# Low parts of the down weights made by VectorE straight from PSUM, more index buffers, and a new order of the five queues

## The chip, the cores and the metric

One Trainium2 chip, all 8 of its cores. Each core runs the same program on its own half of one of four sequences and no core talks to another. The metric is the device time of one execution in microseconds, which is that of the slowest core. Times from a profile are us from the first instruction of the core (its span).

## The reference

`x` is (4, 512, 512) in float32. Three sublayers, each `x + f(layernorm(x))`:

```python
# 1 linear attention: 16 query heads on 8 key/value heads of 32, rotary, features from a random matrix
q, k, v = h @ Wq.T + bq, h @ Wk.T + bk, h @ Wv.T + bv
q, k = rotary(q), rotary(k)
p = (t / norm(t)) @ R.T                                 # for t = q and t = k
qp, kp = concat(sin p, cos p) / sqrt(32)
kv = einsum('bhsf,bhsd->bsfd', kp, v); out = einsum('bhsf,bsfd->bhsd', qp, kv) @ Wo.T + bo
# 2 two int8 SmoothQuant linears with the per-sequence weights side (512 x 512) and ctx (512 x 256)
h = quant_linear(h, side); a = silu(h[:, :256]) * h[:, 256:]; out = quant_linear(a, ctx)
# 3 FFN whose weights are a table of 16 values picked by integer indices
gate, up = h @ lut[gate_idx].T, h @ lut[up_idx].T      # 1376 x 512 indices each
out = (silu(gate) * up) @ lut[down_idx].T              # 512 x 1376 indices
```

## The kernel before

The kernel writes each engine's program as one string of letters, `MERGE`; a letter is a step kind of the table `STEPS`, and its n-th occurrence is that step's n-th instance (`order`, `streams`). All waits are on semaphores inside the steps, so a string sets only what stands ahead of what in one engine's queue. SP issues nearly all DMAs in its string's order; ScalarE issues the spills.

**The FFN weights are decoded on the chip.** The 16-value table is looked up by TensorE. The indices come in 33 chunks of 128 x 512 (22 of gate and up in turn, then 11 of down). Chunk k goes: SP loads the int32 indices (`index`, letter A, `load_idx`) into one of two buffers `idx_raw`; ScalarE turns them into bytes (`compact`, B) and spills them to DRAM (`spill`, C on ScalarE); SP reads them back replicated to all quarters of the partitions (`replicate`, C on SP) into one of four `idx_rep`; VectorE makes four feature tiles by an exclusive or (`features`, D) into a ring of eight; TensorE multiplies each feature tile with the split table, eight matmuls of 128 x 512 on four groups of columns (`decode`, D on PE), into PSUM bank `cb[k % 2]`. So there are 132 D steps on VectorE and 132 on PE.

**High and low parts.** All weights are used as a sum of two float16 numbers. ScalarE copies the bank to the high part (`high`, E). TensorE then subtracts that high part from the same PSUM bank with one matmul of a negative unit matrix, `minus_id` (`remainder`, F), and ScalarE copies what is left to the low part (`low`, G). The first decode step of chunk k+2 waits for the low part of chunk k, since it writes the same bank:

```python
if m == 0 and b >= 2:
    pe.wait_ge(weight_lo, b - 1)
```

**The rest.** ScalarE and VectorE split wqkv into high and low (`weights`, v), one quarter of rows for each of four SP loads (`w_load`, b). For each of four token tiles TensorE makes q, k, v (`qkv`, I); GpSimd multiplies by the sines (`turned`, N), adds (`sum`, O) and takes an inverse root for the norms (`length`, M); VectorE does the cosines, the norm and a transpose (`rot`, P); then projection, sine, score, mask and mix (Q, R, S, T, U, V, W) and the split of the result (`o_high` X, `o_low` Y). The v rows make a round trip through DRAM (`v_spill` l, four DMAs, and `v_fill` m, both on SP) ahead of each mix. Four `wo` steps (Z) and four `x1` steps (0) end the attention. The quantized linears run over peaks, factors, scaling, maxima, rounding, transposes and products, mostly on VectorE, with D steps of later chunks between. The FFN proper (`gate` ~, `up` d, `down` e on PE) waits for the last `u_split` (>); each gate or up step is 12 matmuls of 256 columns, each down step 6 of 512, and the remaining D steps stand between them.

## Time and profile before

| | |
|---|---|
| median of 3 runs | 220.03 us (217.93 to 223.21) |
| the profiled execution's own time | 220.19 us |
| span of its slowest core (core 3) | 218.3 us |
| spans of its other cores | 217.2, 209.3, 217.4, 216.6, 215.7, 216.3, 215.9 us (cores 0, 1, 2, 4 to 7) |
| busy on the page: PE, VectorE, ScalarE, GpSimd | 86%, 68%, 51%, 28% of the span |
| moved by DMA | 29.99 MB, mean 138 GB/s |

The profiled execution took 1.9 us more than its longest span. A busy share is a mean over stages; what bounds a stage is read from that stage. Rows below that name no core are of core 3.

### The profile page before, as it was taken

How to read it: one execution, taken by the hardware profiler on the slowest of the kernel's cores; microseconds unless marked ns; L12 is line 12 of the kernel's file. 1: busy time of each engine (PE TensorE's matmuls, PEld its weight loads, DVE VectorE, ACT ScalarE, POOL GpSimd, SP SyncE). 2: the span in 40 equal slices, each digit the busy share in tenths (PEclk: the TensorE clock that was granted, in tenths of full speed). 3: DMA queues.
4: the chain of work that ended last, by engine and by line, in shares of the span. 5: the costliest groups of instructions: out<-in, count | busy, mean ns of one | idle time of the engine just before them, and what ended most of it. 6: DMA issues, size and time to landing. Idle time of an engine off the chain costs nothing.

```text
span 217.4 us, 5498 instructions; the slowest of 8 cores (209.3 to 218.3 us)
## 1 busy us (share of the span) xinstructions
PE 187.0 (86%) x2223; PEld 99.8 (46%) x2225; DVE 146.8 (68%) x333; ACT 111.8 (51%) x203; POOL 61.2 (28%) x55
## 2 busy tenths in 40 slices
PE   0068799999969899986958988799999999999993
PEld 0023334444544654432423634353788646585541
DVE  2256795999985863999999999999323425070512
ACT  2452884384726564165469956877153324422440
POOL 5002049799993000130350003203021201021110
PEclk9999999999988999999999999999999999999999
DMA  6699588939370867855275856224035033022002
GB/s 166 163 235 269 167 240 221 265 85 301 96 238 16 205 113 259 185 173 144 59 214 147 205 155 182 66 79 157 3 93 115 13 98 109 27 96 63 0 0 96
DMA packets 33442, 29.99 MB, mean 138 GB/s; under 512 B 8391, under 2 KB 24392, under 8 KB 33418
## 3 DMA queue, kind: packets, MB, share of 16 engines
q1 hardware_dynamic: 28666, 27.52, 46.1%
q10 hardware_dynamic: 4752, 2.13, 3.5%
q8 instruction: 17, 0.28, 0.6%
q14 instruction: 7, 0.06, 0.2%
HBM read 26.46 MB, written 3.18 MB: 136 GB/s over the span
## 4 chain that ended last, share of the span: by engine, by line
PE 52%; DVE 24%; DMA 12%; issue 5%; SPq 3%; ACT 2%; POOL 0%; DVEq 0%; ACTq 0%
PE fb L944 18%; PE cb L952 16%; PE qb L944 6%; DVE features L716 6%; DMA region<-wqkv 4%; DMA home<-wo 3%; DMA idx_raw<-gidx 3%; DVE small L870 3%; PE cb L979 2%; PE fb L1022 2%; PE qb L1033 2%; PE qb L1044 2%; DVE small L809 2%; DMA idx_scr<-idx_code 1%; DVE home L823 1%
## 5 line engine op out<-in xcount | busy, mean ns | idle before, releaser
L952 PE MATMUL cb<-features,table 128*32 128x512 fp8e5 (+1 forms) x1056 | 63.7, 380 | 3.0 <-ACT up_l L568 2.4
L716 DVE TENSOR_SCALAR features<-idx_rep,flip_sb 128x1024 uint16<-128x1024 uint16 (+1 forms) x132 | 58.9, 489 | 3.4 <-PE cb L952 2.9
L952 PEld LDWEIGHTS cb<-features,table 128*32 128x32 f16 x1056 | 25.3, 97 | 35.0 <-issue 9.8
L568 ACT ACTIVATE down<-cb 128x512 f16<-128x512 f32 (+1 forms) x22 | 12.6, 592 | 27.0 <-PE cb L952 14.0
L924 DVE TENSOR_TENSOR sil<-sil,fb 128x256 f32<-128x256 f32 (+1 forms) x11 | 4.6, 419 | 31.5 <-PE fb L944 18.1
L944 PE MATMUL fb<-wqkv_h,xnT 128*128 128x512 f16 x64 | 22.1, 410 | 3.8 <-DVE wqkv_l L728 2.0
L550 ACT ACTIVATE idx_code<-idx_raw 128x512 uint8<-128x512 int32 (+1 forms) x33 | 20.3, 618 | 8.3 <-DMA idx_raw<-gidx 6.2
L519 POOL TENSOR_TENSOR home<-sil,home 128x256 f16<-128x256 f32 (+1 forms) x11 | 7.8, 708 | 49.7 <-ACT home L538 49.7
L492 POOL TENSOR_TENSOR rn<-rn,mhalf 128x24 f32<-128x24 f32 x4 | 17.3, 4329 | 1.3 <-DVE rn L755 1.3
L464 POOL TENSOR_TENSOR rstdq<-rstdq,mhalf 128x1 f32<-128x1 f32 x6 | 4.6, 761 | 39.8 <-DVE rstdq L679 39.8
L944 PE MATMUL qb<-down,home 128*128 128x512 f16 (+1 forms) x66 | 15.4, 379 | 0.0
L944 PE MATMUL fb<-xnT,up_h 128*128 128x256 f16 (+1 forms) x88 | 14.9, 273 | 0.0
L944 PE MATMUL fb<-xnT,gate_h 128*128 128x256 f16 (+1 forms) x88 | 14.8, 273 | 0.0
L501 POOL TENSOR_TENSOR region<-region,sin_sb 128x384 f32<-128x384 f32 x8 | 10.7, 1365 | 11.7 <-ACT region L597 11.4
L944 PE MATMUL fb<-wqkv_l,xnT 128*128 128x512 f16 x32 | 13.1, 411 | 0.0
L988 PE MATMUL qb<-id,xa 128*128 128x128 f32 x16 | 3.4, 352 | 11.2 <-ACT xa L532 11.2
L944 PEld LDWEIGHTS fb<-wqkv_h,xnT 128*128 128x128 f16 x64 | 6.6, 103 | 14.0 <-DVE wqkv_l L728 3.3
L944 PE MATMUL fb<-xnT,gate_l 128*128 128x256 f16 (+1 forms) x44 | 12.0, 273 | 0.0
L944 PE MATMUL fb<-xnT,up_l 128*128 128x256 f16 (+1 forms) x44 | 12.0, 272 | 0.0
L944 PE MATMUL fb<-wo_h,region 128*128 128x512 f16 x32 | 10.2, 379 | 0.0
L568 ACT ACTIVATE up_l<-cb 128x512 f16<-128x512 f32 (+1 forms) x11 | 6.4, 584 | 6.9 <-PE cb L979 6.4
L506 POOL TENSOR_TENSOR small<-small,phalf 128x4 f32<-128x4 f32 x2 | 2.4, 1189 | 26.1 <-DVE small L840 26.1
(146 smaller groups left out, 330.7 us busy)
## 6 DMA issues: line engine op xcount, KB each, us to landing
idx_rep<-idx_scr SPq DMA_DIRECT2D x31, 256.0 KB, 3.6
idx_raw<-didx SPq DMA_DIRECT2D x11, 256.0 KB, 3.0
idx_raw<-gidx SPq DMA_DIRECT2D x10, 256.0 KB, 4.1
idx_raw<-uidx SPq DMA_DIRECT2D x10, 256.0 KB, 3.8
region<-wqkv SPq DMA_DIRECT2D x4, 512.0 KB, 7.4
idx_scr<-idx_code ACTq DMA_DIRECT2D x31, 64.0 KB, 2.7
xa<-xperm SPq DMA_DIRECT2D x4, 256.0 KB, 4.7
home<-sideT SPq DMA_DIRECT2D x4, 256.0 KB, 4.4
```

What stands on the lines that cost most here:

```text
L464: nc.gpsimd.tensor_tensor(rstd2[a][:, t:t + 1], rstd2[a][:, t:t + 1], mhalf[:, 0:1], ALU.pow).then_inc(rstd_ready[a], 1)
L492: nc.gpsimd.tensor_tensor(rn[:, m % 2], rn[:, m % 2], mhalf[:], ALU.pow).then_inc(rn_ready, 1)
L501: last = nc.gpsimd.tensor_tensor(half(qsin, a), half(q, 1 - a), half_row(sin_sb, m, a), ALU.mult)
L519: nc.gpsimd.tensor_tensor(hT[0:M, 1, m, :], sil[0:M, m % 2, :], hT[0:M, 0, m, :], ALU.subtract).then_inc(h_lo, 1)
L550: nc.scalar.activation(idx_code[:, b % CODES, 0:columns], idx_raw[:, b % 2, 0:columns], ACT.Copy, scale=float(1 << CODE_SHIFT)).then_inc(c ...
L568: nc.scalar.activation(dst, src, ACT.Copy).then_inc((weight_hi, weight_lo)[part], 1)
L716: V.tensor_scalar(features[:, g % RING, 0:words], idx_rep[:, b % REPS, 0:words], flip_sb[:, m:m + 1], None, ALU.bitwise_xor).then_inc(feat ...
L809: V.tensor_reduce(small[:, PEAK_W[m]:PEAK_W[m] + (KD, KI)[m]], quant[b].wT[m], AX.X, ALU.max, apply_absolute_value=True).then_inc(peak_w_r ...
L870: V.tensor_reduce(small[:, 16 + 4 * i + t:17 + 4 * i + t], quant[b].operands[r][i][:, t, :], AX.X, ALU.max, apply_absolute_value=True).the ...
L924: V.tensor_tensor(sil[0:M, m % 2, :], sil[0:M, m % 2, :], ffn_bank(2 * m + 1)[0:M, 0:OWN], ALU.mult).then_inc(h_ready, 1)
L944: last = T.matmul(dst, a, b, start=start and n == 1, stop=stop and n == total)
L952: last = T.matmul(cb[R * q:R * q + R, k % 2, 0:columns], table[:, part, m, :], slot[:, columns * q:columns * q + columns], start=m == 0 an ...
```

## The change

- Chunks from `DIRECT_FROM` = 22 on (the 11 chunks of down) get no `remainder` on TensorE. Their low part is one VectorE subtraction, the PSUM bank minus the high part, after the high copy. ScalarE's 11 low copies and TensorE's 11 remainders of these chunks are gone. The low semaphore becomes two, one for each engine that writes low parts, and `wait_low` picks the one of the chunk.
- `idx_raw` has four buffers in the place of two (RAW), so load k waits for compaction k-4; the ring of features has ten tiles in the place of eight (RING); there are five replicated buffers in the place of four (REPS).
- The strings of all five engines are new. The G letters on VectorE stand 33 times; the first 22 of them do nothing.

```diff
@@ -46,9 +46,11 @@
 GU_CHUNKS = 2 * OC
 CHUNKS = GU_CHUNKS + OC
 DEC = 512
-RING = 8
-REPS = 4
+RAW = 4
+RING = 10
+REPS = 5
 CODES = 4
+DIRECT_FROM = 22
 R = 32
 QUARTERS = P // R
 GROUPS = LUT // QUARTERS
@@ -61,26 +63,27 @@
 
 MERGE = {
     "SP": (
-        "abcAcacAAbcaCbbgghAACahAniClACinnhCAjmnklAAjmACjlCACjmACAklCCmAooCkAAoCkCCAAoAApACACCACpACACCACCAACCACACCACACC"
+        "gAacabagbcbbchhcACaAAljCnAAiCinlCAnAhkkCnAjjmloCAmCAAmAACAjlCkmCACApCAAkoACAACAACoCACCoAACCpAACCCACCACCCACCCCA"
         "Cff"
     ),
     "Pool": (
-        "qqqNOqMNMONMONMO22228@@@@8@@@@::ddddddddddd"
+        "qqqNqOMNMONOMNMO22228@@@@8@@@@::ddddddddddd"
     ),
     "Activation": (
-        "BCvsuBCvsuBvsvCwBCEBLKJCBuGsCBJLKEEuzJKLBCRGBCGTJKzRBTECBCLEGXRGBCTEXCBzGRXETGzEXBECCBB4BC4CG4G4EGBCEGEB?CCEGB"
-        "(_CEG_B(*_BG*_({{{{*|(ECC-*B-G--BECEGGBEB?CCGECG___(_E{{{*({|GE*BGEG<EC>G<>E~dBC~~BddEG~~Gd~dBCEEGG~CdBBEE~CCB"
-        "dGd~GdCEGE~~dGEdEGG"
+        "BCvsuwsvvusvBCLKJuBCBEszCJKLBBCGuEJCKLEBRBTCGGCRKTJBBEXEzCzGGCRBTLEXECBBRGXTGCCBEzBXCGBC4CBB4ECB4GCCEBCGB4EBGC"
+        "ECE?GGEBC(EG(___*(_{{{{**|(B-B-*-GE-GEGEBCCGE?CGE_(_G_*E_{{{({|G*EGBBBE<<>C>C~dE~C~dEBBC~EEdBd~ECCd~E~Bd~Cd~EE"
+        "dEEd~d~d"
     ),
     "DVE": (
-        "qrqHvurqvDrDDvDuvwDDDDqNMrDuDDDDyDDPMNzDDu}MSPNDDDMNSVDPDDDDVDDYSPDzVYDDDSDzDDYVDDzDY012DD0D1D23D053DD1201532D"
-        "D35D5DD7D8DDDD9DD##@$[[%#]&]^$[D^D$%]#%&[^$D]D{D^&%D{}DD&DD,D,-D,-D-,555-D5DD7D8DDDD9DD##@@@@@$[%[][^]]&[^$]^D"
-        "{{{^%DDD&{DDDDDD,D.D/,:.D;D/D:DD;DD>DD>dddDDDdddDDDDDDDdDDDDDDDdDDDDDDdDDdDDDDDDdDff"
+        "qrqvqurwvrvvHDDDDuqNrMuzDDDDMNPDDDDyDDDDuMNSP}VDDDDSPMNDDDDDDDDYSVPDVDYDDSzDYDVzDDzYDDDDDD01D2}03D1203125D5D30"
+        "D1D2DDD35D5DD7D8DDDD9DD##$@$%#%[&$[][]^&][%D^#&^]$^{D%{D&DDDDDDD,,-D,-5D-,55-D5DD7D8DDDD9DD##@@@@@[[]$^[[%]]D]"
+        "&^DDD^^{{{$D{%D&DDDD,D.,/.:/D:;DGGGGGGGGGGGGGGGGGGGGGGG;DDDD>>dDGDdDGDDdDDDDdDDDDGDDGDGDdDDDdDDDDdDdGDDDDDdGDG"
+        "DdGdGff"
     ),
     "PE": (
-        "tItIDDDItDIFDDDDIIIIDDDDtIIIIQFFIIIIQUDDDDDDDDWUFFQDDDDDDDWUFQWDDDDFUDDWDDDZZZZFFDDDDDDDF6DDFDDDD!FDDDDDDDF)FD"
-        "D`)DD`D``)|++)+F+DDDDDDFD6FDDDDDF!DDDDFD``DD`)D`|)F+DDDDDF+DDDDFDDD=FDDDD=DDDFdd~~~d~d~~~FddeeDDDDDDDDeFFd~eeD"
-        "DDDDDDDF~d~d~FDDDDDDDDdeFdeFDDDDDDDDFeeFee"
+        "ttIIItIDDDDIIIFtIDDDDIIIIDDDDQIIFIFUQIWDDDDDDDDQFFUDDDDDDDDWUQFFWDDDUDDWDDDFZZZZDDFDDDFDDDDDDDF6DDDFD!DDFDDDDD"
+        "DF)D)``D``)F|++)+DD+DDFDDDD6FDDDDDDF!DDDFDDDFD`)D`D`D`|+F)D+DDFDDDDDDD=D=DDDd~~ded~~de~DDDDDDDDDDDDDDDDddd~~d~"
+        "~~eedDDDDDDDDDDDDDDDDe~deedeeee"
     ),
 }
 
@@ -103,6 +106,14 @@
 
 def vector_scaled(r, t):
     return min(t + 1, POOL_FROM[r]) + r * POOL_FROM[0]
+
+
+def direct(k):
+    return k >= DIRECT_FROM
+
+
+def lows(k):
+    return sum(direct(i) == direct(k) for i in range(k + 1))
 
 
 def numbers(first, second=None):
@@ -239,7 +250,7 @@
 
         features = sb("features", [P, RING, QUARTERS * DEC // 2], U16)
         table = sb("table", [P, 2, GROUPS, R], F16)
-        idx_raw = sb("idx_raw", [P, 2, DEC], I32)
+        idx_raw = sb("idx_raw", [P, RAW, DEC], I32)
         idx_code = sb("idx_code", [P, CODES, DEC], U8)
         idx_rep = sb("idx_rep", [P, REPS, QUARTERS * DEC // 2], U16)
 
@@ -293,11 +304,11 @@
         bias_in, bias_hi, bias_ready = sem("bias_in"), sem("bias_hi"), sem("bias_ready")
         weights_hi, weights_lo, wo_hi, wo_lo = sem("weights_hi"), sem("weights_lo"), sem("wo_hi"), sem("wo_lo")
         setup_p, setup_v = sem("setup_p"), sem("setup_v")
-        idx_in, spilled = [sem(f"idx_in_{a}") for a in range(2)], [sem(f"spilled_{a}") for a in range(CODES)]
+        idx_in, spilled = [sem(f"idx_in_{a}") for a in range(RAW)], [sem(f"spilled_{a}") for a in range(CODES)]
         rep_in = [sem(f"rep_in_{a}") for a in range(REPS)]
         diag_ready, compact_ready, features_ready, features_used, remainder_ready = (
             sem("diag_ready"), sem("compact_ready"), sem("features_ready"), sem("features_used"), sem("remainder_ready"))
-        weight_hi, weight_lo = sem("weight_hi"), sem("weight_lo")
+        weight_hi, weight_lo = sem("weight_hi"), [sem("weight_lo_act"), sem("weight_lo_dve")]
         x_in = [sem(f"x_in_{m}") for m in range(TILES)]
         xnat_in, side_in = [sem(f"xnat_in_{m}") for m in range(TILES)], [sem(f"side_in_{t}") for t in range(TILES)]
         ctx_in = sem("ctx_in")
@@ -366,16 +377,16 @@
         def _(sp):
 
             def load_idx(k):
-                if k >= 2:
-                    sp.wait_ge(compact_ready, k - 1)
-                dst = idx_raw[:, k % 2, 0:chunk_columns(k)]
+                if k >= RAW:
+                    sp.wait_ge(compact_ready, k - RAW + 1)
+                dst = idx_raw[:, k % RAW, 0:chunk_columns(k)]
                 if k < GU_CHUNKS:
                     u, w = k // 2, k % 2
                     sp.dma_start(dst.rearrange("p (k n) -> p k n", k=KD),
-                                 (gidx, uidx)[w].rearrange("(k p) n -> p k n", p=P)[:, :, P * u:P * u + WIDTH[u]]).then_inc(idx_in[k % 2], 16)
+                                 (gidx, uidx)[w].rearrange("(k p) n -> p k n", p=P)[:, :, P * u:P * u + WIDTH[u]]).then_inc(idx_in[k % RAW], 16)
                 else:
                     o = k - GU_CHUNKS
-                    sp.dma_start(dst, didx[P * o:P * o + P, :]).then_inc(idx_in[k % 2], 16)
+                    sp.dma_start(dst, didx[P * o:P * o + P, :]).then_inc(idx_in[k % RAW], 16)
 
 
             def replicate(k):
@@ -543,29 +554,29 @@
                     act.wait_ge(setup_p, SETUP_P)
                 elif kind == "compact":
 
-                    act.wait_ge(idx_in[b % 2], 16 * (b // 2 + 1))
+                    act.wait_ge(idx_in[b % RAW], 16 * (b // RAW + 1))
                     if b >= CODES:
                         act.wait_ge(spilled[b % CODES], 16 * (b // CODES))
                     columns = chunk_columns(b)
-                    nc.scalar.activation(idx_code[:, b % CODES, 0:columns], idx_raw[:, b % 2, 0:columns], ACT.Copy,
+                    nc.scalar.activation(idx_code[:, b % CODES, 0:columns], idx_raw[:, b % RAW, 0:columns], ACT.Copy,
                                          scale=float(1 << CODE_SHIFT)).then_inc(compact_ready, 1)
                 elif kind == "spill":
                     act.wait_ge(compact_ready, b + 1)
                     columns = chunk_columns(b)
                     act.dma_start(idx_scr[b, :, 0:QUARTERS * columns].rearrange("r (q n) -> r q n", q=QUARTERS),
                                   idx_code[:, b % CODES, 0:columns]).then_inc(spilled[b % CODES], 16)
-                elif kind in ("high", "low"):
+                elif kind in ("high", "low") and not (kind == "low" and direct(b)):
 
                     part = ("high", "low").index(kind)
                     dst, rows, _ = weight_target(b, part)
                     if part == 0:
                         act.wait_ge(features_used, GROUPS * (b + 1))
                     else:
-                        act.wait_ge(remainder_ready, b + 1)
+                        act.wait_ge(remainder_ready, lows(b))
                     src = cb[0:rows, b % 2, 0:chunk_columns(b)]
                     if b < GU_CHUNKS:
                         src = src.rearrange("p (k n) -> p k n", k=KD)
-                    nc.scalar.activation(dst, src, ACT.Copy).then_inc((weight_hi, weight_lo)[part], 1)
+                    nc.scalar.activation(dst, src, ACT.Copy).then_inc((weight_hi, weight_lo[0])[part], 1)
                 elif kind == "norm":
                     normalize(0, m, n, xa, xa)
                 elif kind == "bias":
@@ -789,6 +800,13 @@
                 elif kind == "o_low":
                     dve.wait_ge(o_hi, n)
                     V.tensor_tensor(o_rows(oT_l, m), mix_rows(), o_rows(oT_h, m), ALU.subtract).then_inc(o_lo, 1)
+                elif kind == "low" and direct(b):
+                    dst, rows, _ = weight_target(b, 1)
+                    src = cb[0:rows, b % 2, 0:chunk_columns(b)]
+                    if b < GU_CHUNKS:
+                        src = src.rearrange("p (k n) -> p k n", k=KD)
+                    dve.wait_ge(weight_hi, b + 1)
+                    V.tensor_tensor(dst, src, weight_target(b, 0)[0], ALU.subtract).then_inc(weight_lo[1], 1)
                 elif kind == "x1":
 
                     dve.wait_ge(xnat_in[m], 16)
@@ -960,6 +978,9 @@
                     last = T.transpose(dst[:, P * k:P * k + P], cols[:, k:k + 1].broadcast_to([P, P]), id32[:])
                 return last
 
+            def wait_low(k):
+                pe.wait_ge(weight_lo[direct(k)], lows(k))
+
             def step(kind, b, m):
                 n = TILES * b + m + 1
                 if kind == "features":
@@ -969,10 +990,10 @@
                         pe.wait_ge(diag_ready, 7)
                     pe.wait_ge(features_ready, g + 1)
                     if m == 0 and b >= 2:
-                        pe.wait_ge(weight_lo, b - 1)
+                        wait_low(b - 2)
                     last = decode(b, m)
                     last.then_inc(features_used, 1)
-                elif kind == "remainder":
+                elif kind == "remainder" and not direct(b):
 
                     dst, rows, columns = weight_target(b, 0)
                     pe.wait_ge(weight_hi, b + 1)
@@ -1108,7 +1129,7 @@
                     if m == 0:
                         pe.wait_ge(x3_lo, OWN_TILES)
                     pe.wait_ge(weight_hi, 2 * m + w + 1)
-                    pe.wait_ge(weight_lo, 2 * m + w + 1)
+                    wait_low(2 * m + w)
                     if m >= 2:
                         pe.wait_ge((silu_ready, h_ready)[w], m - 1)
                     wh, wl = ((gate_h, gate_l), (up_h, up_l))[w]
@@ -1121,7 +1142,7 @@
                         pe.wait_ge(x3_lo, OWN_TILES)
                     pe.wait_ge(h_lo, m + 1)
                     pe.wait_ge(weight_hi, GU_CHUNKS + m + 1)
-                    pe.wait_ge(weight_lo, GU_CHUNKS + m + 1)
+                    wait_low(GU_CHUNKS + m)
                     M = WIDTH[m]
                     for t in range(OWN_TILES):
                         row = slice(P * t, P * t + P)
```

## Rows read from the trace of the kernel before

**Rows 1.** Spans and granted TensorE clock of the cores.

```profile
core 1: 209.3 us, clock 1.000
...
core 3: 218.3 us, clock 0.992
```

**Rows 2.** Windows of core 3: length, then busy us of each engine (instructions).

```profile
0.00:33.70 33.70, 15.63 (x91) 6.31 (x95) 16.81 (x39) 14.55 (x20) 4.91 (x15) 0.95 0.73 195
33.70:84.80 51.10, 48.08 (x865) 24.82 (x858) 44.67 (x71) 30.61 (x53) 35.61 (x17) 1.00 0.69 187
84.80:155.20 70.40, 62.07 (x680) 28.42 (x681) 65.63 (x179) 45.32 (x85) 12.97 (x13) 1.00 0.53 142
155.20:214.40 59.20, 59.20 (x594) 39.39 (x593) 19.05 (x43) 21.23 (x47) 7.77 (x11) 1.00 0.20 56
```

**Rows 3.** Timeline of core 3, SP's queue: start, length, line, what is issued.

```profile
10.72 0.50 SPq L408 DMA_DIRECT2D region<-wqkv  x1
...
14.50 0.60 SPq L386 DMA_DIRECT2D idx_rep<-idx_scr  x1
15.14 1.05 SPq L408 DMA_DIRECT2D region<-wqkv  x2
```

**Rows 4.** Timeline of core 3, ScalarE and GpSimd at the end of loading.

```profile
25.93 1.04 ACT L577 ACTIVATE wqkv_h<-region 128x1024 f16<-128x1024 f32 x1
...
33.70 2.74 POOL L501 TENSOR_TENSOR region<-region,sin_sb 128x384 f32<-128x384 f32 x2 [13.96 <-ACT region L597]
```

**Rows 5.** Windows of core 3 while loading; the last two columns: DMA share, GB/s.

```profile
0.00:10.00 10.00, 0.00 (x0) 0.00 (x0) 1.19 (x4) 1.64 (x2) 2.90 (x12) 1.00 0.72 166
10.00:20.00 10.00, 5.55 (x16) 2.43 (x17) 6.51 (x18) 5.58 (x9) 2.01 (x2) 1.00 0.72 193
```

**Rows 6.** Timeline of core 1 at the same marks, to the y steps.

```profile
20.34 1.06 ACT L577 ACTIVATE wqkv_h<-region 128x1024 f16<-128x1024 f32 x1 [0.24 <-DMA region<-wqkv]
...
26.91 2.76 POOL L501 TENSOR_TENSOR region<-region,sin_sb 128x384 f32<-128x384 f32 x2 [9.45 <-ACT region L597]
...
75.84 0.38 PE L1053 MATMUL fb<-bias_h,ones 128*128 128x512 f16 x1
...
205.48 1.34 DVE L928 SCALAR_TENSOR_TENSOR xa<-qb,xa 128x512 f32<-128x512 f32 x2 [6.13 <-PE qb L944]
```

**Rows 7.** Timeline of core 3: last sum, first output projection, y steps.

```profile
69.14 1.81 POOL L482 TENSOR_TENSOR region<-region 128x768 f32<-128x768 f32 x1
...
84.78 0.38 PE L1053 MATMUL fb<-bias_h,ones 128*128 128x512 f16 x1
...
214.43 1.34 DVE L928 SCALAR_TENSOR_TENSOR xa<-qb,xa 128x512 f32<-128x512 f32 x2 [6.14 <-PE qb L944]
```

**Rows 8.** Timeline of core 5: first turned step, a score block, first output projection.

```profile
27.30 2.69 POOL L501 TENSOR_TENSOR region<-region,sin_sb 128x384 f32<-128x384 f32 x2 [9.43 <-ACT region L597]
...
61.85 0.53 PE L1033 MATMUL qb<-region 32*32 32x64 f32 x21 [2.31 <-issue]
...
82.16 0.38 PE L1053 MATMUL fb<-bias_h,ones 128*128 128x512 f16 x1
```

**Rows 9.** Groups by form, core 3: busy us, mean ns, then idle time before.

```profile
L716 DVE TENSOR_SCALAR features<-idx_rep,flip_sb 128x1024 uint16<-128x1024 uint16 x124 | 56.2, 493 | 4.5 <-PE cb L952 2.3 <-DMA idx_rep<-idx_scr 2.1
...
L568 ACT ACTIVATE down<-cb 128x512 f16<-128x512 f32 x20 | 11.5, 592 | 24.2 <-PE cb L952 13.2 <-PE cb L979 11.0
...
L748 DVE TENSOR_TENSOR xnT<-qb,xnT 128x512 f16<-128x512 f32 x4 | 2.7, 682 | 0.2 <-ACT xnT L584 0.2
```

**Rows 10.** Chain that ended last, core 3, in the FFN: start, length, what.

```profile
175.17 3.57 PE cb L952 x64
...
180.14 0.43 PE cb L979 x2
```

**Rows 11.** Line 755 on core 3: duration in ns, least, median, most.

```profile
L755 DVE TENSOR_SCALAR rn<-rn x4: 178/454/964, 35.5 to 59.4; 128x24 f32<-128x24 f32 x4
```

**Rows 12.** DMA issues of core 3: count, KB each, median us to landing.

```profile
region<-vscr SPq DMA_DIRECT2D x4, 128.0 KB, 4.1
```

## The prediction

> **What bounds the kernel now.** I read the cores first: core 3 spans 218.3 us, six others are within 3 us of it, core 1 has only 209.3 [rows 1]. The profiled execution took 220.19 us on a slowest span of 218.3 (core 3); the 1.9 us around the span I carry along unchanged. The median of the runs shown is 220.03, so the sum below, made against 220.19, moves over to the median as it stands.
>
> Then the windows of core 3, cut at four marks that I looked up in the timeline [rows 2]. The reader is to see a different limit in each. Up to 33.7 us every engine has idle time while the DMA share is 0.73: loading. From there to 84.8 (attention) TensorE is busy 48.1 of 51.1, VectorE 44.7, GpSimd 35.6, the last almost all of it in one chain that ends with the step at 69.14 [rows 7]. From 84.8 to 155.2 (projection, quantized linears) VectorE is busy 65.6 of 70.4. From 155.2 to 214.4 (the FFN) TensorE is busy 59.2 of 59.2.
>
> Then the same marks on other cores. Loading ends (GpSimd's first "turned" step) at 33.70 on core 3, 26.91 on core 1 [rows 4, 6], 27.30 on core 5 [rows 8]; the first output-projection matmul starts at 84.78, 75.84 and 82.16 [rows 6 to 8]. From there to the last y step it is 129.65 on core 3 and 129.64 on core 1 [rows 6, 7]. So all of the difference between cores lies ahead of the output projection, and what follows it is a fixed 129.6 us: 70.4 and 59.3. The change has to be costed in these three pieces.
>
> **FFN: the remainders.** TensorE has no gap there, so what leaves it leaves the end. After 155.2 nine of the eleven removed remainder matmuls stand in the chain, two of them as 0.43 us [rows 10], so 0.215 each and at least 1.94 for nine; with the small latency behind some of them the nine take 2.15. Their replacement is eleven VectorE subtractions of 128x512 from PSUM; the nearest row, same shape and types, has 682 ns [rows 9], 7.5 us in all, ten of them after 155.2, where VectorE is busy 19 of 59.2 us [rows 2]. That cover is ample on the sum; the doubt is the turnaround. PE writes two cb banks in turn, so chunk k+2 needs chunk k's low part gone: high copy on ScalarE, low on VectorE, 0.59 and 0.68 [rows 9] plus some 0.4 of hand-over, about 1.7 us, while PE decodes the next chunk, four steps of 0.446 (64 matmuls, eight to a step, take 3.57 us in the chain [rows 10]), 1.78 us. It fits by 0.1 us. In the new VectorE order each low stands behind features that the ring of ten lets run ahead, and four chunks run in one go, so two chances in each of two runs to be late; if the cover is gone I bound that at 0.5 each, 2 us. ScalarE's eleven low copies also go; it waits in this stage anyway, so nothing for that. I take -2.0 (from -2.2 to 0).
>
> **Loading: the order.** Before, SP issues the second load of wqkv only at 10.72, behind an index load that waits for ScalarE's first compaction, and the third and fourth at 15.14, behind the replication of chunk 0 that waits for its spill to land (14.50) [rows 3]. The last of the four is converted at 25.93, and 7.8 us later GpSimd starts; on core 1 it is 20.34 and 6.6 us [rows 4, 6]. In the new order nothing that waits stands ahead of any wqkv load: with RAW = 4 the index loads do not wait, the first replication stands behind, and bqkv, bo too are early. Up to and with the last wqkv load SP then puts 3.37 MB in the queue within about 6 us. At the rates of this trace, 166 GB/s in the first 10 us and 193 in the next [rows 5], that is 1.66 MB and then 1.71 / 0.193 = 8.9 us, landed by 18.9 us. With 6.6 to 7.8 us behind it, GpSimd starts at 25.5 to 26.7; I take 26.3, 7.4 us earlier than on core 3. Ends: 5.0 (the queue moves no faster than in the first 10 us: 20.3, and 8.4 behind it, 0.6 more than core 3 had, as the first x tiles' steps now stand among the weights') and 8.5 (193 GB/s from the start: 17.5, and 7.7 behind it). The moved small loads (id, lut, cos, sin, flip) cost SP some 0.45 each, ahead of nothing that is waited for.
>
> **Attention: more work in the same time.** GpSimd's steps are the same. But chunk 0's and chunk 1's features now fall after the start: VectorE has 24 feature steps between the first "turned" and the last rotation where it had 19, each about 0.41 when back to back (0.493 alone [rows 9]): +2.05 on an engine that is busy 44.7 of 51.1. SP now stands at the first v spill ahead of the replication of chunk 1, and at the last v spill (behind ScalarE's third sine, then the copy) ahead of the replication of chunk 8 and of the v fill that the last mix waits for; that fill takes 4.1 us to land [rows 12]. From the landing time I estimate 1 us on the last mix. REPS and RING themselves add no instruction. So +3.0. Ends from rows: the stretch from start to projection is 51.1 on core 3, 48.9 on core 1 and 54.9 on core 5 [rows 4, 6 to 8], so from -2.2 to 3.8 + 2.05 = +5.9.
>
> **Projection and quantized linears.** VectorE's busy stretch. Five features move ahead of the first x1 step (58 stand behind it where 63 stood), but between the fourth x1 and the fold three more stand than before, +1.0 (three of 0.41, less a shift step that moves ahead). The second weight peak leaves the path ahead of the results, though those then wait for ScalarE's copies: -0.1. One feature fewer stands between results and the second scaling: -0.4; the last product follows sooner: -0.8. New wait: that peak now needs the context load, issued only when the last o_low is done; behind it stands the second x1 with about 0.8 us to spare. I count none. So -0.3 (from -2 to +2).
>
> **Sum.** 220.2 - 7.4 + 3.0 - 0.3 - 2.0 = 213.5 us.
>
> **A rule that speaks against it.** First the row: VectorE's 128x24 maximum takes 178 ns at best and 964 at worst [rows 11]; the slow one, at 35.5 us, ends just as a GpSimd multiply does. The Trainium skill, "SBUF — State Buffer", section "SBUF: two separate sides", says that VectorE and GpSimd share a port pair as an exclusive lock: one of them blocks for the other's whole instruction. The trace agrees. By that rule each of the five features pushed into GpSimd's chain may cost 0.964 - 0.178 = 0.79 rather than be hidden there, up to 3.9 us on top.
>
> **Rivals.**
> (a) Attention does not stretch: with the loads gone the start is 26.3 and the stretch as on core 1, 48.9. Then 220.2 - 7.4 - 2.2 - 0.3 - 2.0 = 208.3. For it: core 1 did that with this code. Against: PE and VectorE get more to do in it.
> (b) VectorE and GpSimd hold each other up, by the mechanism of rows 11: five features at 0.79 in the place of 0.41 each are +1.9, and as many on the GpSimd steps that wait for them: 217.3.
> (c) The new order does not do what it says: wqkv still lands late, because the same bytes are merely queued earlier. The start then gains 2 to 3 us, all of which the fuller attention eats, and only the remainders are left: 217.9.
> (d) Slower: PE's supply of instructions. On core 5 PE stood 2.31 us in the middle of a score block with nothing to wait for that the profile shows [rows 8], and the stretch took 54.9, 6.0 more than on core 1. Such a gap falls in the rows of 64 tiny matmuls while DMA is busy (share 0.69 [rows 2]); prefetching four index chunks makes DMA busier just there. The end is late from the point where the stretch exceeds 48.9 + 2.2 + 7.4 + 2.3 = 60.8, two such events on one core; a third makes 226.
>
> **How the numbers follow.** Forecast (212 to 215.5) 0.45; (a) and what lies between it and the forecast 0.24; (b) and (c) together 0.25; (d) 0.06. A measurement of this kernel can tell about 2% (4.4 us) from no change, that is 215.6 and 224.4. Forecast and (a) give faster 0.69; (b) and (c) same, with a part of (d), 0.27; slower 0.04. The range reaches down to 207, below (a) by part of the quantized stretch's bound, and up to 219, past (c).
>
> **What would show it.** After: wqkv's last conversion near 19 to 20 us and GpSimd's first multiply near 26 on every core; the cores closer together at that mark; start to projection 51 to 57 us; projection to FFN 68 to 72; the FFN 57 to 59 with no remainder of the down weights and no waits of PE for "down". Wrong if the loads land no earlier, if PE stands for VectorE's lows in the two runs of sixteen decode steps, or if VectorE stands at feature steps for replications.

## The result and the profile after

The changed kernel takes 217.38 us (median of 20 runs, 216.27 to 218.85), the kernel before 220.68 in as many beside it: ratio 0.990, 95% interval 0.987 to 0.993. The change gains 1%, where I had forecast 3% (213.5 us). The profiled execution took 218.53 us, 1.7 less than the 220.19 that the forecast was made against; its slowest core is now core 1. Ratios, and the times in the table of the experiments, leave out slow executions, in which one die (cores 0 to 3, or 4 to 7) ran at a lower clock or the time lay over 1.5% above the fastest of the same kernel.

First the spans and clocks of the cores after, against [rows 1].

```profile
core 1: 216.5 us, clock 0.982
...
core 5: 206.8 us, clock 1.000
```

The eight cores now spread over 9.7 us; without core 1, the fast one of before, seven lay within 2.6. Over the 20 runs the mean core spans 211.6 us, the slowest 215.4 on average, and each of the eight is the slowest at least once. The windows of core 1, cut at the marks of [rows 2] (first multiply of GpSimd, first output projection, first FFN matmul, y):

```profile
0.00:26.48 26.48, 11.25 (x62) 5.62 (x66) 14.97 (x35) 12.16 (x16) 4.00 (x15) 1.00 0.67 190
26.48:84.70 58.22, 50.77 (x895) 25.91 (x887) 50.12 (x76) 33.57 (x57) 36.86 (x17) 1.00 0.73 193
84.70:155.63 70.93, 64.91 (x678) 28.08 (x677) 65.87 (x181) 44.21 (x84) 12.42 (x13) 0.95 0.51 147
155.63:212.62 56.99, 56.99 (x584) 38.97 (x585) 25.06 (x54) 15.34 (x36) 7.48 (x11) 1.00 0.16 49
```

and of core 5, the fastest, which runs the same program:

```profile
0.00:25.19 25.19, 10.60 (x62) 5.46 (x66) 14.39 (x32) 12.16 (x16) 4.00 (x15) 1.00 0.72 200
25.19:77.99 52.80, 50.29 (x895) 26.00 (x888) 48.33 (x78) 33.46 (x57) 36.83 (x17) 1.00 0.80 213
77.99:145.95 67.96, 62.02 (x678) 27.50 (x677) 65.63 (x181) 44.21 (x84) 12.43 (x13) 1.00 0.51 154
145.95:202.94 56.99, 56.99 (x584) 38.94 (x585) 25.05 (x54) 15.34 (x36) 7.47 (x11) 1.00 0.15 48
```

Slowest against slowest, core 1 here and core 3 before: loading 7.2 us shorter, attention 7.1 longer, projection and quantization 0.5 longer, the FFN 2.3 shorter. On the mean of the eight cores it is 4.4 shorter (30.4 to 26.0), 4.1 longer (51.9 to 56.0), 1.6 shorter (70.4 to 68.8) and 2.3 shorter. The loading gain is there (answering to [rows 4, 6], timeline of core 1, ScalarE's last weight copy and GpSimd's first multiply):

```profile
19.42 1.04 ACT L588 ACTIVATE wqkv_h<-region 128x1024 f16<-128x1024 f32 x1
...
26.48 2.74 POOL L512 TENSOR_TENSOR region<-region,sin_sb 128x384 f32<-128x384 f32 x2 [11.96 <-ACT region L608]
```

and attention takes nearly all of it back, on core 1 as on the mean. Cores 1 and 5 differ most at chunk 3's features. On core 1 its replication is issued behind the second v spill on SP (timeline of SP, then of VectorE, then of GpSimd: start, length, what):

```profile
36.65 1.81 SPq L404 DMA_DIRECT2D vscr<-region  x4
38.51 1.63 SPq L397 DMA_DIRECT2D idx_rep<-idx_scr  x1
...
44.09 4.72 DVE L727 TENSOR_SCALAR features<-idx_rep,flip_sb 128x1024 uint16<-128x1024 uint16 x4 [0.87 <-DMA idx_rep<-idx_scr]
...
39.54 5.09 POOL L503 TENSOR_TENSOR rn<-rn,mhalf 128x24 f32<-128x24 f32 x1
44.39 1.85 POOL L493 TENSOR_TENSOR region<-region 128x768 f32<-128x768 f32 x1
46.38 2.14 POOL L512 TENSOR_TENSOR region<-region,sin_sb 128x384 f32<-128x384 f32 x2
51.49 1.82 POOL L493 TENSOR_TENSOR home<-home,region 128x768 f32<-128x768 f32 x1 [2.96 <-DVE home L774]
```

The four features take 4.72 us beside GpSimd's sum and multiplies, and then GpSimd itself stands 2.96 us for what VectorE has queued behind them. On core 5 the same four come while GpSimd is in its power:

```profile
41.06 1.68 DVE L727 TENSOR_SCALAR features<-idx_rep,flip_sb 128x1024 uint16<-128x1024 uint16 x4 [0.20 <-DMA idx_rep<-idx_scr]
...
38.87 4.16 POOL L503 TENSOR_TENSOR rn<-rn,mhalf 128x24 f32<-128x24 f32 x1
```

They start 3.0 us later on core 1 (1.7 counted from GpSimd's first multiply) and take 3.0 us more. Cores 4 and 7 show the same (waits of 3.32 and 1.31 us, then 3.57 and 4.64 us for the four).

The place behind the spill is not by itself what makes the replication late. All eight cores issue it between 37.2 and 39.3 us, core 0 later than core 1 and still in time (its SP, then its VectorE, with no wait):

```profile
38.82 0.52 SPq L397 DMA_DIRECT2D idx_rep<-idx_scr  x1
...
41.87 1.67 DVE L727 TENSOR_SCALAR features<-idx_rep,flip_sb 128x1024 uint16<-128x1024 uint16 x4
```

It landed 5.6, 6.2 and 6.0 us after its issue on cores 1, 4 and 7, and 3.0 to 3.9 us after it on the other five. The order leaves no room for the longer landing; why it is longer on some cores no run shows.

Core 3 comes to the same by another transfer: VectorE stands for a side load, and features of chunk 4 then fall beside a multiply.

```profile
51.51 2.29 DVE L827 TENSOR_REDUCE small<-home 128x4 f32<-128x2048 f32 x1 [1.75 <-DMA home<-sideT]
53.71 0.68 DVE L798 TENSOR_TENSOR region<-qb,mask_sb 128x512 f32<-128x512 f32 x1
54.31 3.16 DVE L727 TENSOR_SCALAR features<-idx_rep,flip_sb 128x1024 uint16<-128x1024 uint16 x4
```

### The profile page after: what moved, and what is told of

It reads as the page before. It is cut to its first block, busy times and chain, and to the rows that moved or that the text cites. A ratio compares the mean times of both kernels' runs of the same rounds, so it can differ in the third digit from the quotient of the medians.

```text
span 216.5 us, 5475 instructions; the slowest of 8 cores (206.8 to 216.5 us)
## 1 busy us (share of the span) xinstructions
PE 184.5 (85%) x2214; PEld 98.7 (46%) x2214; DVE 157.4 (73%) x344; ACT 105.3 (49%) x192; POOL 60.8 (28%) x55
## 4 chain that ended last, share of the span: by engine, by line
PE 54%; DVE 20%; DMA 9%; ACT 7%; issue 5%; SPq 2%; POOL 2%; ACTq 0%; DVEq 0%
PE fb L962 18%; PE cb L970 16%; DVE features L727 7%; PE qb L962 6%; DMA region<-wqkv 3%; DMA region<-ctxT 3%; DMA idx_rep<-idx_scr 3%; ACT home L641 2%; PE fb L1118 2%; PE fb L1043 2%; PE qb L1065 2%; PE qb L1009 2%; PE qb L1054 2%; DVE home L841 1%; ACT xa L543 1%
## 5 line engine op out<-in xcount | busy, mean ns | idle before, releaser
L970 PE MATMUL cb<-features,table 128*32 128x512 fp8e5 (+1 forms) x1056 | 65.6, 389 | 2.5 <-ACT up_l L579 1.8
L727 DVE TENSOR_SCALAR features<-idx_rep,flip_sb 128x1024 uint16<-128x1024 uint16 (+1 forms) x132 | 61.1, 506 | 7.3 <-PE cb L970 5.7
L970 PEld LDWEIGHTS cb<-features,table 128*32 128x32 f16 x1056 | 25.6, 98 | 34.2 <-issue 12.8
L503 POOL TENSOR_TENSOR rn<-rn,mhalf 128x24 f32<-128x24 f32 x4 | 19.2, 4789 | 2.4 <-DVE rn L766 2.4
L475 POOL TENSOR_TENSOR rstdq<-rstdq,mhalf 128x1 f32<-128x1 f32 x6 | 4.0, 672 | 38.2 <-DVE rstdq L690 38.2
L579 ACT ACTIVATE down<-cb 128x512 f16<-128x512 f32 (+1 forms) x11 | 6.5, 592 | 15.2 <-PE cb L970 15.2
L962 PE MATMUL fb<-wqkv_l,xnT 128*128 128x512 f16 x32 | 12.9, 403 | 0.0
L809 DVE TENSOR_TENSOR down<-cb,down 128x512 f16<-128x512 f32 (+1 forms) x11 | 7.6, 687 | 6.7 <-ACT down L579 6.7
L675 ACT ACTIVATE sil<-fb 128x256 f32<-128x256 f32 (+1 forms) x11 | 4.2, 380 | 13.8 <-PE fb L962 12.9
L1009 PEld LDWEIGHTS qb<-id,xa 128*128 128x128 f32 x16 | 2.4, 179 | 17.2 <-issue 12.4
```

The costliest lines, as they stand in the source:

```text
L503: nc.gpsimd.tensor_tensor(rn[:, m % 2], rn[:, m % 2], mhalf[:], ALU.pow).then_inc(rn_ready, 1)
L579: nc.scalar.activation(dst, src, ACT.Copy).then_inc((weight_hi, weight_lo[0])[part], 1)
L727: V.tensor_scalar(features[:, g % RING, 0:words], idx_rep[:, b % REPS, 0:words], flip_sb[:, m:m + 1], None, ALU.bitwise_xor).then_inc(feat ...
L809: V.tensor_tensor(dst, src, weight_target(b, 0)[0], ALU.subtract).then_inc(weight_lo[1], 1)
L962: last = T.matmul(dst, a, b, start=start and n == 1, stop=stop and n == total)
L970: last = T.matmul(cb[R * q:R * q + R, k % 2, 0:columns], table[:, part, m, :], slot[:, columns * q:columns * q + columns], start=m == 0 an ...
```

## The experiments

All are edits of the changed kernel or the one before. The table gives, over the eight cores of each profile in us: A1, from GpSimd's first multiply to the end of its last sum; A2, from there to the first output projection; Q, from there to the FFN; F, the FFN to the y step; then the median time and the ratio to the kernel before on the same chip. The 220.7 of the first row is the median of all 20 executions beside the result; on the chips of the experiments the kernel before took 218.9 to 221.0, so times of different rows compare through their ratios.

| run | A1 | A2 | Q | F | us | ratio (95%) |
|---|---|---|---|---|---|---|
| before | 36.7-38.0 | 12.3-17.0 | 70.4 | 59.3 | 220.7 | |
| after | 39.9-45.2 | 12.9-15.0 | 67.9-70.9 | 57.0 | 217.4 | .990 (.987-.993) |
| rep_ahead | 39.0-42.7 | 13.0-17.1 | 67.9-69.5 | 57.0 | 215.5 | .989 (.980-.998) |
| split_ahead | 43.0-43.4 | 13.6-18.0 | 68.0-69.5 | 57.0 | 218.4 | 1.001 (.995-1.007) |
| direct_only | 37.2-37.4 | 12.9-18.5 | 70.6-71.1 | 58.2 | 221.1 | 1.013 (.993-1.034) |
| loading_only | 37.2-37.6 | 12.8-19.6 | 70.4 | 59.3 | 225.6 | one run |
| length_ahead | 39.0-42.4 | 13.8-20.7 | 68.0-70.4 | 57.0 | 216.9 | .983 (.977-.988) |
| lengths_ahead | 38.2-40.0 | 15.4-19.8 | 68.0-69.6 | 57.0 | 217.0 | .989 (.983-.995) |
| pe_shifted | 39.1-41.4 | 13.1-20.0 | 68.0-70.3 | 57.0 | 223.2 | 1.010 (1.004-1.017) |
| length_and_shift | 38.9-42.3 | 12.3-17.1 | 68.0-70.4 | 57.0 | 221.7 | 1.003 (.999-1.006) |
| lengths_and_shift | 38.1-41.4 | 14.6-21.8 | 68.0-69.9 | 57.0 | 221.4 | 1.002 (.997-1.007) |
| light_traffic | 39.0-42.1 | 12.3-14.4 | 67.9-71.0 | 57.0 | 213.3 | .972 (.963-.982) |
| traffic_early | 39.0-41.8 | 15.4-20.7 | 68.0-70.4 | 57.0 | 218.9 | .996 (.991-1.001) |
| filled | 39.0-40.6 | 13.5-20.4 | 68.8-69.1 | 57.0 | 216.5 | .985 (.976-.994) |
| lengths_filled | 38.1-40.0 | 15.5-18.4 | 68.8-68.9 | 57.0 | 215.0 | .983 (.974-.992) |
| early_filled | 39.0-40.3 | 17.0-20.9 | 68.4-70.8 | 57.0 | 219.1 | .994 (.989-1.000) |
| after_again | 39.0-41.7 | 12.7-18.8 | 68.0-70.5 | 57.0 | 217.8 | .989 (.977-1.001) |
| rep_ahead_again | 39.0-43.9 | 12.8-17.8 | 68.0-69.8 | 57.0 | 215.5 | .982 (.968-.995) |

**rep_ahead: is it the late replication?**

```diff
-SP "...aAAljCnAAiCinlCAnA..."
+SP "...aAACnAAljiCinClAnA..."
```

> The changed kernel with SP's queue altered in two places: the replication of chunk 1, a side load and index loads 4 and 5 ahead of the first v spill, the replication of chunk 3 ahead of the second. Theory: the attention stretch grew on the slowest cores because the replication of chunk 3 stands behind a v spill on SP, so VectorE waits for it (0.9 to 3.3 us on cores 1, 4, 7) and its four features then fall beside GpSimd's multiplies and take up to 2.0 us each. Then that wait shrinks below 0.5 us on every core, no feature in attention takes over 1 us, the longest stretch falls from 59.3 to about 55 us, and the time from 217.4 to 213.5 to 215 us. Rival: the DMA engines are simply full between 30 and 50 us (share 0.8 to 0.98), so the replication lands as late as before and the time stays within 216.5 to 218.5 us.

The waits for replications in attention fell to 0.2 us at most. On six cores A1 is 39.0 to 40.0 and no feature takes over 0.49 us; on cores 2 and 3 VectorE stands 2.01 and 1.72 us for a side load, one or two features behind it still take 1.23 us, and A1 is 42.7 and 42.3. The longest attention stretch is 59.4 us, no shorter than in the changed kernel and not the 55 that I expected: on core 3 it is an A1 of 42.3 and an A2 of 17.1. Here is the features' line in attention (duration in ns: least, median, most) on core 1 after:

```profile
L727 DVE TENSOR_SCALAR features<-idx_rep,flip_sb x24: 443/481/2035, 34.6 to 67.1; 128x1024 uint16<-128x1024 uint16 x24
```

and on core 0 of rep_ahead:

```profile
L727 DVE TENSOR_SCALAR features<-idx_rep,flip_sb x28: 445/479/482, 34.4 to 71.6; 128x1024 uint16<-128x1024 uint16 x28
```

The theory holds for A1 where nothing else is late. The time, 215.5 us, fell between the two forecasts, and its ratio, .989, is no better than the change's .990. What it is worth in time was tried again on one chip.

> The changed kernel itself, on the chip of the next three for comparison: 217.4 us as before; from the first multiply to the last sum 40 us on the cores whose replication of chunk 3 comes in time and 42 to 45 on the others, at least two of eight.

> rep_ahead once more beside the changed kernel. Theory that the late replication is a good part of what the slowest core lost: 1 to 2.5 us less than the changed kernel on the same chip, the lists of times not overlapping much. Rival that TensorE's late instructions and the clock alone set the slowest core: less than 1 us.

217.8 and 215.5 us, but the lists overlap (215.3 to 218.5, 214.6 to 217.4, five and four executions): about 2 us, not settled. The mean core spans 211.2 us in both; the slowest 215.2 on average against 213.8, so what the order moves is the slowest core. In after_again A1 is 41.3 to 41.7 on five cores, a little under the 42 to 45 that I expected: three behind the replication of chunk 3, two behind a side load (VectorE waits 1.45 and 1.47 us). One core of rep_ahead_again still had A1 of 43.9, by a third transfer: ScalarE stood 3.16 us for a load of wo, VectorE 3.00 us for the copy of it, and a feature behind that fell beside a multiply. Which transfer is late comes and goes between executions; the order shifts how often it matters.

**split_ahead: the same features put beside the multiplies on purpose.**

```diff
-DVE "...DDDDyDDDDuMNSP}V..."
+DVE "...DDDDyuMNDDDDSP}V..."
```

> The changed kernel with three VectorE steps (the last x split, length 2, turned 2) ahead of the four features of chunk 3. Theory (late replication, then features held up beside GpSimd): the replication lands as late as before, but what TensorE and GpSimd wait for no longer stands behind it: GpSimd's wait for VectorE's cosine product falls from 3.0 to 3.4 us on cores 1, 4, 7 to under 1 us, the longest stretch by some 2 to 3 us, and the time to about 215 us. Rival: VectorE is full in attention and the sum of its work sets the stretch, whatever stands first: no change, 217 us.

GpSimd's wait for the cosine product is gone, but nothing was won, and nothing stayed equal either: the features now fall beside GpSimd's multiplies on every core, and A1 is 43.0 to 43.4 on all eight. VectorE, then GpSimd, of core 4:

```profile
47.55 4.70 DVE L727 TENSOR_SCALAR features<-idx_rep,flip_sb 128x1024 uint16<-128x1024 uint16 x4
...
46.87 2.77 POOL L512 TENSOR_TENSOR region<-region,sin_sb 128x384 f32<-128x384 f32 x2
49.71 1.87 POOL L493 TENSOR_TENSOR home<-home,region 128x768 f32<-128x768 f32 x1
...
59.52 2.69 POOL L512 TENSOR_TENSOR region<-region,sin_sb 128x384 f32<-128x384 f32 x2 [3.63 <-ACT region L608]
```

The four had nothing to wait for, and lasted 4.70 us, to just behind the end of GpSimd's sum. What stands behind them now is the part and the rotation that TensorE's next steps need, so GpSimd waits further on. With that replication in time on every core, A1 is 3.3 us longer (43.2 against 39.9); so a late replication matters because it moves the features under the multiplies.

**direct_only and loading_only: the parts alone.**

```diff
 # before.py with DIRECT_FROM = 22, one G for each of chunks 22 to 32 on VectorE
-DVE "...d/D:DD;DD>DD>dddDDDdddD..."
+DVE "...D/D:DDG*23;DD>DD>ddGdGDDDdddD..."
```

> The kernel before with one part of the change alone: low parts of the down weights by VectorE, old buffers and old order elsewhere. My term for it was -2.0 us in the FFN: the stretch from the first FFN matmul to the last y step falls from 59.26 to 57.0 to 57.5 us, all else as before, time 218.5 us where the kernel before has 220.7. Rival: TensorE stands for VectorE's low parts in the two runs of eight decode steps and in the old order nothing is won: 220 to 221 us.

F fell by 1.02 us, half of the term: in my placing a low part stands ahead of the last feature, and TensorE waits 0.74 us for that feature. Q rose by 0.28 by the low part of chunk 22. Its time, 221.1 us, is nearer the rival but says nothing (interval .993 to 1.034).

```diff
-SP (before) "abcAcacAAbcaCbbgghAAC..."
+SP          "gAacabagbcbbchhcACaAAAC..."
```

> The kernel before with one part of the change alone: SP's new order up to the fourth x load, old buffers and the old order of everything else. GpSimd's first multiply starts near 26 to 27 us on every core. Theory that the new order of the feature steps and replications made attention longer: here the stretch from there to the output projection stays 49 to 55 us as before, and the time is 213 to 215 us. Rival, that loads brought forward by themselves make attention longer (a fuller DMA queue, or a stretch set by index loads that come no earlier): 55 to 59 us, time 217 to 220 us.

A miss of mine: ScalarE's old order has the compaction of chunk 1 ahead of the second weight copy, and that index load now stands behind all weights; ScalarE waits 4.12 us for it on core 0, the last copy is at 25.6 to 28.2 and the start at 32.1 to 34.7 us. So SP's order alone does not bring the early start; it needs ScalarE's with it. A1 stayed 37.2 to 37.6, but with the loading not moved this decides nothing.

**length_ahead, lengths_ahead: where do the undisturbed 2.7 us of A1 come from?** (39.9 us on core 5, 37.2 on most cores before.) On GpSimd of core 5 waits for the lengths are 1.18, 0.44 and 1.27 us where before one of 1.27 stood; one multiply takes 3.42 instead of 2.69 and one sum 2.41 instead of 1.81: 2.9 us.

```diff
-DVE "...uqNrMuz..."       # length_ahead: M (length 0) ahead of r (shift 3)
+DVE "...uqNMruz..."
-DVE "...VDDDDSPMNDD..."   # lengths_ahead: also M (length 3) ahead of P (rotation 2),
+DVE "...VDDDDSMPNDD..."   # and on ScalarE the fourth J ahead of the second T
```

> rep_ahead with one more swap: on VectorE the first length step stands ahead of the fourth shift step, which waits for GpSimd's small power. In the changed kernel GpSimd then stands 1.17 us for that length on every core. Theory: five more features are not what lengthens attention on the undisturbed cores (39.95 us from the first multiply to the last sum, 37.2 before); GpSimd's own chain is, by waits of 1.17 and 1.27 us and by slower multiplies beside VectorE. Then that stretch falls by about 1.2 us on every core, to 38.8, and the time from 215.5 to 214.3 us. Rival: VectorE is full, so the wait only moves to a later length: 39.9 and 215.5 us again.

> rep_ahead with both length moves (first length ahead of the fourth shift, fourth length ahead of the third rotation, the fourth square ahead of the second sine), without the idle instructions. GpSimd's chain: from the first multiply to the last sum 38.2 us as in lengths_and_shift, where rep_ahead has 39.95. Theory that this chain sets attention: the projection starts 1.7 us earlier and the time is 213.5 to 214.5. Rival: behind the last sum the third rotation's lateness gives it back, and the time stays 215 to 216 us.

The first moved nothing (A1 39.0 to 42.4): its rival. The second took 1.75 us off A1 on most cores, and A2 grew from rep_ahead's 13.0-17.1 to 15.4-19.8: given back, its rival too, and at 217.0 us above both forecasts.

**pe_shifted: TensorE's gaps without a releaser.**

```diff
+for _ in range(330):            # two waits to an instruction
+    pe.wait_ge(setup_p, 1)
 for kind, b, m in order("PE"):
```

> rep_ahead with 165 instructions that do nothing (waits already fulfilled) at the head of TensorE's queue, where it idles. In all runs so far TensorE's gaps without a releaser lie at the same places of its program whatever the core: 36 matmuls into the second mix, 24 into the third, at the last of the fourth score, that is 256 instructions apart, counting a load and a multiplication for each matmul record. Theory: there the next block of instructions has not arrived, later the busier DMA is. With 165 more the places move to the decode steps between the third mix and the fourth score, to matmul 14 of the third score and 27 of the fourth mix; the gaps of 0.8 to 2.2 us at the last matmul of the fourth score vanish on all cores, and the stretch from the last sum to the projection (13.0 to 17.1 us) becomes 12 to 14.5; time 214 us. Rival: the gap comes from what that matmul needs, so it stays at the last one of the fourth score, 0.8 to 2.2 us, and the time at 215.5.

The gap at the last matmul of the fourth score is gone on all cores, and the new ones stand where counted: 14 matmuls into the third score, 27 into the fourth mix. TensorE of core 4:

```profile
76.91 0.94 PE L1054 MATMUL qb<-region 32*32 32x64 f32 x50 [1.07 <-issue]
...
84.48 0.63 PE L1065 MATMUL qb<-region 32*32 32x64 f32 x27
87.37 0.75 PE L1065 MATMUL qb<-region 32*32 32x64 f32 x37 [2.25 <-issue]
```

So the places belong to the count of instructions and not to what the matmuls read: 127 matmuls of two instructions each lie from one to the next, and the 165 idle ones moved them by 82. That a block of 256 instructions arrives late there is the reading that fits. The page's queue of instructions agrees (after; packets, MB, share):

```profile
q8 instruction: 17, 0.28, 0.6%
```

0.28 MB in 17 packets is 16.5 KB each, and the 2214 matmuls and as many weight loads on that page are 17 times 256 instructions and a rest. The Trainium skill, "Runtime: NRT & Kernel Launch", section "Terms", has the engines' instruction memory refilled in 16 KiB blocks, and the trace agrees. The time did not follow: the idle instructions took 0.11 us each (TensorE's first matmul starts at 18.86 us), so GpSimd's start came 6.5 us late, and the gap had only moved: A2 is 13.1 to 20.0, not the 12 to 14.5 that I expected. The next two carry the same delay and add nothing to the question.

> Both of the last two edits. If both theories hold they add: from the first multiply to the last sum 38.8 us, from there to the projection 12 to 14.5, time about 213 us. If only one holds, 214 to 215; if neither, 215.5.

> The last kernel with one more pair of moves: the fourth length ahead of the third rotation on VectorE, and ScalarE's fourth square ahead of its second sine. GpSimd's wait of 1.27 us for that length goes, at the price of a third rotation some 1.5 us later. Theory that GpSimd's chain sets attention: 37.6 us from the first multiply to the last sum and another 1 us gained, 212 us. Rival: the third rotation is what projection and score wait for, and what is gained ahead of the last sum is lost behind it: no gain on the last kernel, or up to 1.5 us lost.

**light_traffic, traffic_early: do the gaps come of the traffic?**

```diff
-columns = QUARTERS * chunk_columns(k)
+columns = QUARTERS * chunk_columns(k) // (8 if 7 <= k < 11 else 1)
 # index loads 12 to 16: first quarter of rows; third xnat load: first quarter of columns
```

> rep_ahead with less to move between about 60 and 85 us: the replications of chunks 7 to 10 move an eighth of their columns, index loads 12 to 16 a quarter of their rows, the third natural x load a quarter of its columns (those chunks and that residual are then not the reference's); not an instruction is added or taken away. Theory: TensorE's gaps at the 256-instruction places are its next instructions arriving late beside this traffic. Then the gap at the last matmul of the fourth score (0.8 to 2.2 us in rep_ahead) falls below 0.5 us on every core, the granted clock keeps its upper level behind it, and the stretch from the last sum to the projection is 12.3 to 13.3 us on all eight cores instead of 13.0 to 17.1; slowest core 1 to 3 us earlier, 213 us. Rival: an instruction block takes its time whatever else moves: gaps and stretch as in rep_ahead.

From 0.8-2.2 us the gap shrank to 0-1.1, A2 to 12.3-14.4, with the granted clock at 1.00 on all cores from 68 to 84 us, and two executions took 212.6 and 214.1. Smaller bytes, smaller gap: the theory's direction, though neither below 0.5 us nor at most 13.3 on every core. The kernel leaves out data that the result needs, so its time is no candidate. What a long gap does is seen in length_ahead on core 6 (windows: granted clock third from the end):

```profile
74.00:78.00 4.00, 3.26 (x127) 2.07 (x127) 2.20 (x4) 2.61 (x5) 0.00 (x0) 1.00 0.79 214
78.00:82.00 4.00, 1.80 (x17) 0.58 (x17) 2.11 (x5) 0.46 (x1) 0.00 (x0) 0.71 0.87 242
82.00:86.00 4.00, 4.00 (x88) 2.48 (x88) 2.43 (x6) 1.77 (x4) 0.00 (x0) 0.50 0.11 32
```

After a gap of 2.42 us the clock is at its lower level, 1.2 GHz; the mix behind it takes 1.93 instead of 1.10 us, three decode steps 2.63 instead of 1.48, and A2 is 20.7.

```diff
-SP "...ljmloCAm..." ... "j" "k" "k" later
+SP "...ljmloCjkkAm..."
```

> rep_ahead with the last wo load and the last two natural x loads (0.75 MB) issued near 53 us, where the DMA share is 0.6, instead of near 70, 74 and 88 us. Theory that traffic makes TensorE's instructions late: the gap at the last matmul of the fourth score falls from 0.8 to 2.2 us towards the 0 to 1.1 us of light_traffic, the stretch from the last sum to the projection to 12.5 to 14.5 us, time 0.5 to 2 us below rep_ahead. Rival: the replications and index loads that remain are enough for the gap, or those behind the moved loads in SP's queue come later: no gain, or up to 1 us lost.

Moving the bytes instead of removing them lost 3 us against rep_ahead_again on the same chip, more than the 1 us of the rival: the replication of chunk 6 then lands late (VectorE waits 2.60 us for it on core 2, and its features take 3.08). The gap itself stayed at 0 to 2.1 us.

**filled: the clock in the quantized linears.** After, in windows of core 1 24 to 32 us behind the projection:

```profile
108.70:112.70 4.00, 2.73 (x21) 0.77 (x19) 4.00 (x8) 1.08 (x2) 2.91 (x3) 0.62 0.30 107
112.70:116.70 4.00, 4.00 (x41) 1.50 (x44) 4.00 (x16) 2.19 (x4) 1.27 (x2) 0.52 0.00 0
```

the clock is mostly at its lower level, and VectorE then waits 2.24 us for a transpose; core 0 kept 1.00 there and has Q 67.96.

```diff
+def fill(count):
+    for _ in range(count):
+        T.matmul(fb[:, 3, :], ones2[:], bias_h[:, 0:512], start=True, stop=True)
 # fill(5) ahead of the first spread and of the decode of chunk 14
```

> rep_ahead with ten matmuls of 128x512 that nothing reads in TensorE's two waits of 1.3 us in the first quantized linear (five ahead of the first spread, five ahead of the decode of chunk 14). In the changed kernel the stretch from projection to FFN is 67.95 us on five cores, but 70.93, 70.42 and 69.49 on cores 1, 2 and 7, where the granted clock stood at 0.5 to 0.6 for some 4 to 8 us just behind these waits. Theory: the waits let the clock fall; with the filling it stays at its upper level and all eight cores take 67.9 to 68.2. Rival: the fall has another cause (the gaps ahead of it, chance), one to three cores still take 69.4 or more. Time 0 to 2 us less than rep_ahead, by which core is slowest.

Q is 68.8 to 69.1 on all eight, with the clock at 1.00 from 100 to 120 us: the fall is gone, at a price of 0.85 us for the filling. The time, 216.5 us, is not below rep_ahead's. Five matmuls beside lengths_ahead held Q at 68.8 to 68.9 on all eight again; with three, beside traffic_early, the fall came back on four cores (Q 68.4 on four, 69.9 to 70.8 on the rest), and the time was above its forecast:

> lengths_ahead with the filling of the run filled. If both hold, 38.2 us to the last sum and 68 us from projection to FFN on every core, 212.5 to 214 us; what is left between cores is then TensorE's gaps alone. If neither moves the end, 215 to 216 us.

> traffic_early with a smaller filling of TensorE's two waits in the first quantized linear, three matmuls each in the place of five. With five, projection to FFN was 68.8 to 69.07 us on all eight cores, where it was 67.95 to 71.04 without. With three: 68.2 to 68.5 on all eight if that is still enough, 1.5 to 3 us more on some core if not. Time 212.5 to 214 us if both theories hold; 215 if neither moves the slowest core.

lengths_filled, 215.0 us, where I had put it if neither edit moved the end, and rep_ahead, 215.5, are the best that ran with the whole work; their intervals overlap with each other and with the change's.

## Why the prediction was wrong

- **Loading, -7.4:** -7.2 from slowest core to slowest; the last weight copy starts at 18.5 to 20.6, GpSimd at 25.2 to 27.4 us on all cores. The mechanism and the new start were right. The 33.7 us that I counted from was the latest start of the eight; on their mean the gain is 4.4.
- **Attention, +3.0:** the step that failed, together with the core on which I added it up. It measured +7.1 (58.2, core 1), above its upper bound of +5.9, as on cores 4 and 7 (59.3 and 57.8 us). The undisturbed core, 52.8, is 1.3 below my 54.1: the work itself was sized well. The delays were not: the mean of eight is 56.0, 4.1 more than before. I counted SP's stand at the first and the last v spill and passed over the second, behind which chunk 3's replication waits with no room for a landing of 5.6 to 6.2 us; and I priced a feature on a GpSimd multiply at 0.79 us more, where the trace has up to 2035 ns for 480 and the chain behind waits as well.
- **The path:** the sum followed core 3 alone, the core with the latest start and an attention (51.1) below the mean of eight (51.9). Core 5 of [rows 8] started at 27.30 and took 54.9. My own terms put on it give 215.7 - 1.0 + 3.0 - 0.3 - 2.0 = 215.4 us, or 217.3 with the 1.9 around the span: nearly all of the loading term belonged to cores that were late in loading, and the slowest of eight is found only by a sum for each. That this is the measured 217.4 is in part luck, as the delays changed too.
- **Projection and quantization, -0.3:** -2.4 on undisturbed cores, below my bound of -2, and +0.5 on core 1, because TensorE's clock fell there. VectorE is busy 65.6 us before and on core 5 after; its idle time fell from 4.8 to 2.3 us, more than my four items made of it. The context load cost core 1 0.71 us, the wait that I had counted at none.
- **FFN, -2.0:** -2.27, no wait on VectorE's low parts. Right.
- **The rivals:** (b) named the mechanism behind most of core 1's excess (A1 43.70 against 39.94), though not the late transfer that sets it off. It had 0.25 together with (c). That its 217.3 us was the time is in part luck: it added 1.9 twice for five features, where core 1 shows 3.0 more for four features and a wait of 2.96. I had left the rule in a sentence beside the sum; the Trainium skill, "SBUF — State Buffer", section "SBUF: two separate sides", gives it as an exclusive lock for the whole instruction, on VectorE's side for operations in a two-port mode or with two inputs in SBUF. The trace agrees with it for GpSimd's multiplies and sums. Not for GpSimd's power: beside its 4.2 us features take 0.44 to 0.49. (d)'s gaps are real, on fixed places and of the size of those before (after: 0.6 to 1.6 us at the last matmul of the fourth score; before: up to 2.55 in a score). They and the clock help to decide which core is slowest.
- Sum of the terms as measured on core 1: -7.2 + 7.1 + 0.5 - 2.3 = -1.9, rounded; the spans, 218.3 and 216.5, differ by 1.8.

What stays open: why the same transfer lands after 3 us on one core and after 6 on another, and how the 2 to 5 us between the mean and the slowest core divide among late transfers, gaps and clock in any one execution; the runs show each of the three by itself, not their shares.

## What to carry over

Where eight cores run one program and the slowest counts, make the sum for every core and not for the slowest alone, and size a step by what delays it can meet on any core. The gain of the mean is not that of the slowest: on the chip of after_again the mean core went from 214.7 to 211.2 us, the slowest from 217.6 to 215.2 on average. Look for each transfer what stands ahead of it in its queue, and what its consumer falls beside if it lands 3 us late. An undisturbed core's trace (here core 5) tells what the order is worth, the difference to the slowest what there is to win.

## What the hardware showed

- A feature of 128x1024 uint16 takes 0.44 to 0.49 us beside GpSimd's power and up to 2.04 beside its sum or multiply (after, rep_ahead_again).
- The same 256 KB replication, issued at the same place of the queue, landed after 3.0 us on one core and after 6.2 on another of the same execution (after).
- TensorE's gaps without a releaser stand 256 instructions of its program apart, 0.2 to 3.5 us when blocks of 64 small matmuls stand just ahead; 165 idle instructions moved the places by as many (pe_shifted).
- An instruction of TensorE's queue that holds two fulfilled waits and nothing else costs 0.11 us (165 of them, pe_shifted).
